# Making the first head's query and key pieces during the second layer norm, and spreading the second routing over attention iterations 0 to 5

### What does this kernel compute?

```python
xn = _layernorm(x)
# attention
qs, ksem = heads(xn @ wq_sem), heads(xn @ wk_sem)
qg, kg = _rope(heads(xn @ wq_geo)), _rope(heads(xn @ wk_geo))
g = sigmoid(gate_logit)
scores = g * (qs . ksem) / 8 + (1 - g) * (qg . kg) / 8
attn = softmax(where(causal, scores, -1e9))
out = (attn @ v) @ wo
# experts
logits = xn @ gate_w.T                      # 60 experts
weights, sel = top_k(softmax(logits), 4)    # 4 of them for each token
sparse = sum over chosen experts of weight * (silu(gate) * up) @ w2.T
shared = shared expert * sigmoid(xn @ shared_gate_w.T)
x = x + out + shared + sparse
```

### What does the change do?

The first head's pieces 0 and 1 are made between the groups of the second layer norm, pieces 2 and 3 behind them, in banks 6 and 7 by turns. The float32 transposed tokens lie in two buffers, one for each batch. The first scores wait for two pieces and not four, and the router's groups 2 and 3 run behind them. Every step of the routing gets a place in the attention iterations: maxima and indices in 0, the hot table in 1, sum and scan in 2, ranks in 3 (in two parts, both in bank 7), slots in 3 to 5, table and weights in 5. The second pair of heads is therefore written out ahead of the loop. Scatters run from iteration 6 on, two in each of iterations 6, 7 and 28 to 31. The rsqrt of layer norm group 3 stands behind the first rotation on GpSimd.

```diff
...
+            four(1, False)
+            with eng.Fori(2, PAIRS_H - 1) as hp:
...
-        FIRST_BANK = (6, 7, 0, 1)
+        FIRST_BANK = (6, 7, 6, 7)
+        RANK_EXPERTS = ((0, 28), (28, E1))
+        def router(pe, q):
+            pe.wait_ge(s_xnT1, q + 1)
+            for i in range(q * GT, (q + 1) * GT):
+                for c in range(DC):
+                    last = pe.matmul(ps[:, 4 + q // 2, (i % 8) * (E1 + 1):(i % 8 + 1) * (E1 + 1)],
+                                     xnT1[q // 2][:, c, (i % 8) * P:(i % 8 + 1) * P], rw1[:, c, :], start=c == 0, stop=c == DC - 1)
+            last.then_inc(R1.logits_ready, 1)
+        def take_logits(act, half):
+            act.wait_ge(R1.logits_ready, 2 * half + 2)
+            act.copy(R1.logit[:, 8 * half:8 * half + 8, :], ps[:, 4 + half, 0:8 * (E1 + 1)]
+                     .rearrange("p (i e) -> p i e", e=E1 + 1)).then_inc(s_logit, 1)
...
-            pe.wait_ge(s_xnr, NG)
-            pe.wait_ge(s_split, 2)
-            for p in range(2, 4):
-                query_key(pe, p, 0, 0, FIRST_BANK[p])
-            route_pe(pe, R1)
-            pe.wait_ge(s_ql, 4)
+            pe.wait_ge(s_xnT1, NG - 1)
+            pe.wait_ge(s_ql, 2)
             scores(0, 0, 0)
+            pe.wait_ge(s_xnT1, NG)
             scores(0, 1, 0)
-            pe.wait_ge(s_rank, 1)
-            pe.wait_ge(s_split, NG)
+            for q in range(2, 4):
+                router(pe, q)
+            def ranks(part):
+                e0, e1 = RANK_EXPERTS[part]
+                c0 = 0 if part else E1
+                pe.wait_ge(s_e7, piece_fill(1, 1, 1 + part))
+                if part == 0:
+                    pe.wait_ge(R1.m_ready, 1)
+                    pe.matmul(ps[:, 7, 0:E1], ones_b[:], R1.cum[:, :, NT - 1], start=True, stop=True)
+                o = ps[:, 7, c0:c0 + (e1 - e0) * NT]
+                pe.matmul(o, before[:], R1.m[:, e0:e1].rearrange("p e i -> p (e i)"), start=True, stop=False)
+                pe.matmul(o, ones_b[:], R1.cumx[:, e0:e1].rearrange("p e i -> p (e i)"), start=False, stop=True).then_inc(R1.ranks_ready, 1)
             def body(hp, c, last):
                 it, pair = 4 * hp + c, 2 * hp + c // 2
                 b, hh = c // 2, c % 2
                 next_b = ((c + 1) % 4) // 2
                 for qt in range(8):
+                    if first(it) and qt < 2:
+                        pe.wait_ge(s_logit, qt + 1)
+                    if first_heads(hp) and c == 1 and qt in (0, 4):
+                        pe.wait_ge(s_split, 3 + qt // 4)
                     transposes(it, qt)
                     if qt < 6:
                         scores(it, qt + 2, hh)
                     elif not last:
                         scores(it, qt + 2, 1 - hh)
+                    if first_heads(hp) and c == 3:
+                        if qt in (3, 5):
+                            ranks(qt // 2 - 1)
+                        if qt in (4, 6):
+                            pe.wait_ge(s_rank, qt // 2 - 1)
...
+        def first_rounded(act, p):
+            act.wait_ge(s_rot, p + 1)
+            act.copy(qkr[:, 0, p % 2, (p // 2) * 512:(p // 2 + 1) * 512], t1[:, p % 2, :]).then_inc(s_qr, 1)
...
+            def round_tokens(q):
+                act.wait_ge(s_xnT1, q + 1)
+                act.copy(xnr[:, :, q * 512:(q + 1) * 512], xnT1[q // 2][:, :, (q % 2) * 512:(q % 2 + 1) * 512]).then_inc(s_xnr, 1)
             exp_tile(0, 0, 0)
             exp_tile(0, 1, 0)
+            take_logits(act, 1)
             def body(hp, c, last):
                 it, pair, hh = 4 * hp + c, 2 * hp + c // 2, c % 2
...
                             take_output(qt)
                     elif qt < 6 or not last:
                         exp_tile(it, qt + 2, hh)
+                    if first(it):
+                        if qt == 0:
+                            rounded(3, 3, 0)
+                        if qt in (1, 3):
+                            round_tokens(2 + qt // 2)
+                    elif first_heads(hp) and c < 3:
+                        if c == 1 and qt == 0:
+                            act.wait_ge(s_top, 2)
+                        softmax_sums(8 * (c - 1) + qt)
+                    elif first_heads(hp) and qt == 1:
+                        act.activation(R1.weight[:, :, 0:K1], R1.weight[:, :, 0:K1], ACT.Exp).then_inc(s_w1a, 1)
+                        act.activation(R1.weight[:, :, K1], R1.logit[:, :, E1], ACT.Exp, scale=-1.0).then_inc(s_w1a, 1)
...
+        def route1_top(v, half):
+            v.wait_ge(s_logit, half + 1)
+            for i in range(8 * half, 8 * half + 8):
+                last = v.max(R1.top[:, i, :], R1.logit[:, i, 0:E1])
+            step1(v, last)
+        def route1_index(v, half):
+            for i in range(8 * half, 8 * half + 8):
+                last = v.max_index(R1.idx[:, i, :], R1.top[:, i, :], R1.logit[:, i, 0:E1])
+            step1(v, last)
+        def route1_gaps(v):
+            v.tensor_scalar(neg_top[:], R1.top[:, :, 0], -1.0, None, ALU.mult).then_inc(s_top, 1)
+            v.tensor_tensor(R1.weight[:, :, 0:K1], R1.top[:, :, 0:K1], R1.top[:, :, 0:1].to_broadcast([P, NT, K1]),
                             ALU.subtract).then_inc(s_top, 1)
...
+            step1(v, v.tensor_copy(idx_b[:], R1.idx[:, :, 0:K1].rearrange("p i k -> p k i")))
+        def route1_hot(v, k):
+            step1(v, v.tensor_tensor(R1.hot[:, k], iota_b[:].unsqueeze(2).to_broadcast([P, E1, NT]),
+                                     idx_b[:, k].unsqueeze(1).to_broadcast([P, E1, NT]), ALU.is_equal))
+        def route1_marks(v, k):
+            step1(v, v.tensor_tensor(R1.m[:], R1.m[:] if k > 1 else R1.hot[:, 0], R1.hot[:, k], ALU.add))
...
+        def route1_ranks(v, part):
+            e0, e1 = RANK_EXPERTS[part]
+            v.wait_ge(R1.ranks_ready, part + 1)
+            if part == 0:
+                step1(v, v.tensor_scalar(R1.cnti[:], ps[:, 7, 0:E1], float(P - 1), None, ALU.add))
+                step1(v, v.tensor_scalar(R1.cnti[:], R1.cnti[:], 7, None, ALU.arith_shift_right))
+                step1(v, v.tensor_copy(R1.tiles[:], R1.cnti[:]))
+                step1(v, v.tensor_tensor_scan(R1.upto[:], R1.ecmp[:], R1.tiles[:], 0.0, ALU.mult, ALU.add))
+                step1(v, v.tensor_tensor(R1.base[:], R1.upto[:], R1.tiles[:], ALU.subtract))
+                step1(v, v.tensor_scalar(R1.base[:], R1.base[:], float(P), None, ALU.mult))
+            c0 = 0 if part else E1
+            v.tensor_tensor(R1.rank[:, e0:e1], ps[:, 7, c0:c0 + (e1 - e0) * NT].rearrange("p (e i) -> p e i", i=NT),
+                            R1.base[:, e0:e1].unsqueeze(2).to_broadcast([P, e1 - e0, NT]), ALU.add).then_inc(s_rank, 1)
+        def route1_slots(v, k):
+            if k == 0:
+                v.wait_ge(s_rank, 2)
+            step1(v, v.tensor_tensor(R1.prod[:], R1.rank[:], R1.hot[:, k], ALU.mult))
+            step1(v, v.tensor_reduce(R1.slotf[:, k, :], R1.prod[:].rearrange("p e i -> p i e"), AX.X, ALU.add))
...
+        def first_turned(dve, p):
+            dve.wait_ge(s_a7, p + 1)
+            w(dve, s_ql, p - 1)
+            dve.tensor_tensor(t1[:, p % 2, :], ps[:, FIRST_BANK[p], :], rope_t[:, 0, (p // 2) * 512:(p // 2 + 1) * 512], ALU.mult).then_inc(s_e7, 1)
+        def first_rest(dve, p):
+            dve.wait_ge(s_qr, p + 1)
+            o = (slice(None), 0, p % 2, slice((p // 2) * 512, (p // 2 + 1) * 512))
+            dve.tensor_tensor(qkl[o], t1[:, p % 2, :], qkr[o].bitcast(F32), ALU.subtract).then_inc(s_ql, 1)
...
             dve.wait_ge(s_mask, 2)
             max_tile(0, 0, 0)
             max_tile(0, 1, 0)
+            rest(2, 2, 0)
...
-                    if first_heads(hp) and c < 2 and qt in (3, 7):
-                        route1_slots(dve, routed, 2 * c + qt // 4)
-                    if first_heads(hp) and c == 1 and qt == 7:
-                        route1_table(dve, routed)
-                    if first_heads(hp) and c == 2 and qt == 1:
-                        weights1(dve)
+                    if first(it):
+                        if qt == 0:
+                            rest(3, 3, 0)
+                        if qt == 1:
+                            route1_top(dve, 0)
+                        if qt == 2:
+                            token_differences(dve, 2)
+                        if qt == 3:
+                            route1_index(dve, 0)
+                        if qt == 4:
+                            token_differences(dve, 3)
+                        if qt == 5:
+                            route1_top(dve, 1)
+                        if qt == 6:
+                            route1_index(dve, 1)
+                        if qt == 7:
+                            route1_gaps(dve)
+                    if first_heads(hp) and c == 1 and qt % 2 == 1:
+                        route1_hot(dve, qt // 2)
+                    if first_heads(hp) and c == 2:
+                        if qt in (1, 3, 5):
+                            route1_marks(dve, qt // 2 + 1)
```

(191 more changed lines are left out.)

69 lines of the change are left out of this document (9 added, 60 removed).

### What did one profiled run look like?

How to read it: one execution, slowest core, us unless ns; L and a number is a source line. 1 busy time by engine, 2 the same in 40 slices (tenths; PEclk the granted TensorE clock), 3 DMA queues, 4 the chain that set the end, 5 groups by cost and what they waited for, 6 DMA issues and landing times.

```text
span 1844.3 us, 33782 instructions
## 1 busy us (share of the span) xinstructions
PE 1699.6 (92%) x9274; PEld 1369.8 (74%) x9274; DVE 1197.1 (65%) x2422; ACT 1017.9 (55%) x2287; POOL 774.8 (42%) x789
## 2 busy tenths in 40 slices
PE   5399989448999999999999999999997999999998
PEld 2265656347888888888888888888886777777787
DVE  4799973677876676766666767667663434334487
ACT  3599944145666666656666665666563444444322
POOL 1489861432444444444434343444440233222374
PEclk9599999669999999999999999999998999999999
DMA  4652239500000000000000000000103999999633
GB/s 147 250 229 107 98 115 284 169 1 7 26 27 7 27 15 12 20 21 18 22 6 26 15 9 23 17 10 23 44 8 117 294 316 317 322 317 319 204 110 97
DMA packets 100411, 193.38 MB, mean 105 GB/s; under 512 B 15460, under 2 KB 59748, under 8 KB 97748
## 3 DMA queue, kind: packets, MB, share of 16 engines
q1 hardware_dynamic: 58836, 108.76, 18.7%
q0 software_dynamic: 17152, 47.67, 8.1%
q10 hardware_dynamic: 24336, 35.98, 5.8%
HBM read 140.84 MB, written 51.51 MB: 104 GB/s over the span
## 4 chain that ended last, share of the span: by engine, by line
PE 76%; DVE 10%; issue 5%; ACT 4%; DMA 3%; ACTq 1%; POOL 1%; SPq 0%; DVEq 0%; POOLq 0%
PE ps L861 11%; PE ps L924 10%; PE ps L863 10%; PE ps L862 9%; PE ps L586 9%; PE ps L603 7%; PE ps L1822 5%; PE ps L914 5%; PE ps L1816 3%; PE ps L577 2%; PE ps L594 2%; ACT sw L990 1%; DVE t L1228 1%; DVE otl L1236 1%; DVE negmax L1216 1%
## 5 line engine op out<-in xcount | busy, mean ns | idle before, releaser
L1331 POOL TENSOR_TENSOR sw<-sw,rope_t 64x512 f32<-64x512 f32 x128 | 164.7, 1287 | 534.5 <-ACT sw L990 501.6
L1015 ACT ACTIVATE pb<-ps,negmax 128x128 f32<-128x128 f32 (+7 forms) x256 | 190.9, 746 | 154.9 <-DVE negmax L1216 153.3
L924 PEld LDWEIGHTS ps<-pt,v 128*128 128x128 f32 x1280 | 242.1, 189 | 40.8 <-DVE xr L1244 2.6
L924 PE MATMUL ps<-pt,v 128*128 128x256 f32 (+1 forms) x1280 | 270.5, 358 | 2.1 <-DVE xr L1244 2.0
L554 POOL DMA_DIRECT2D w2r<-in_w x148 | 77.2, 522 | 321.4 <-PE ps L603 274.6
L1002 ACT COPY pt<-ps 128x512 f32<-128x512 f32 (+3 forms) x384 | 171.6, 484 | 57.6 <-PE ps L914 41.4
L1216 DVE TENSOR_REDUCE negmax<-ps 128x1 f32<-128x128 f32 (+7 forms) x256 | 194.0, 758 | 8.8
L637 DVE SCALAR_TENSOR_TENSOR ga<-th,ps 128x176 f32<-128x176 f32 x148 | 49.9, 337 | 227.1 <-ACT th L618 227.1
L1334 POOL TENSOR_TENSOR t<-t,sw 64x512 f32<-64x512 f32 x128 | 165.9, 1296 | 26.2 <-POOL sw L1331 15.3
L586 PE MATMUL ps<-w13r,xt 128*128 128x352 f32 x496 | 169.5, 464 | 0.0
L914 PE MATMUL ps<-ident,pb 128*128 128x128 f32 x1152 | 167.6, 273 | 0.6 <-ACT pb L1015 0.6
(11 more groups left out here) (230 smaller groups left out, 4026.4 us busy)
## 6 DMA issues: line engine op xcount, KB each, us to landing
w13r<-in_w SPq DMA_DIRECT2D x124, 352.0 KB, 5.6
w2r<-in_w POOLq DMA_DIRECT2D x148, 176.0 KB, 6.0
result<-yy ACTq DMA_DIRECT2D x148, 128.0 KB, 4.9
crow<-c_rows SPq DMA_DIRECT2D x32, 512.0 KB, 3.6
t<-sorted SPq DMA_DIRECT2D x124, 128.0 KB, 5.3
sorted<-zeros ACTq DMA_DIRECT2D x15, 1024.0 KB, 16.9
hc<-in_w SPq DMA_DIRECT2D x24, 352.0 KB, 6.1
wraw<-in_wqk SPq DMA_DIRECT2D x16, 256.0 KB, 2.7
```

Of the source, the lines that this page charges most:

```text
L924: last = pe.matmul(ps[:, 6, c0:2 * P], v[:, j, hd], pt[g % 2][:, j, c0:2 * P], start=j == 0, stop=j == 2 * g + 1)
L1015: act.activation(pb[:, qt % 2, 0:cols], ps[:, bank:bank + 2, :].rearrange("p a n -> p (a n)")[:, 0:cols], ACT.Exp, bias=negmax[:, par, qn: ...
```

### What were the times without the change?

| what | value |
|---|---|
| median of 3 runs | 1854.69 us (1849.87 to 1855.93) |
| profiled execution, its own time | 1845.97 us |
| span in the profile | 1844.3 us |
| mean granted TensorE clock | 0.961 |
| TensorE busy | 1699.6 us, 92% |
| VectorE busy | 1197.1 us, 65% |
| ScalarE busy | 1017.9 us, 55% |
| GpSimd busy | 774.8 us, 42% |

### What happened to the run time?

Run time went down by 1.1%.

| what | before | after |
|---|---|---|
| median | 1855.29 us (1849.87 to 1855.93, 4 runs) | 1830.15 us (1823.76 to 1839.14, 4 runs) |
| ratio to before | | 0.9888, 95% interval 0.9856 to 0.9919 |
| profiled execution, its span | 1844.3 us | 1837.4 us |
| mean granted clock | 0.961 | 0.975 |
| PE, DVE, ACT, POOL busy | 1699.6, 1197.1, 1017.9, 774.8 us | 1702.5, 1191.6, 1015.8, 778.6 us |

The kernel is 25.1 us faster by the medians; the ratio 0.9888 is 20.8 us, and its interval 15.0 to 26.7 us.

What follows compares the result with a forecast made beforehand. TensorE was taken to set the pace in attention, but to idle ahead of it while VectorE makes the second routing. 31 us gained less 12.5 given back made 18.5 us faster: 1836 us, range 1824 to 1849.

Steps and rivals of the forecast that it cites:

- 31 us for this: Ahead of attention: first scores near 386 us with only two rotated pieces needed, about 31 us less in front.
- the right wait: Ahead of attention: rank matmuls start 21.18 us late at 411.21 us, while VectorE makes the second routing.
- a clock that stays high: In front of the first scores: 1 or 2 of the 31 us gained come from the clock staying high.
- The 5 us for maxima, indices and differences: Iteration 0 takes 11 us of VectorE work (maxima, indices, two differences) where slack is little: 5 us lost.
- its total: About 28 us of VectorE work moves into iterations 0 to 5; 12 us of slots were already in 0 and 1.
- The wait for the ranks: In iteration 3, waiting for the ranks costs about 1.5 us.
- The bursts: Bursts of ScalarE sums and VectorE table steps, hot step and scan standing before a row maximum, cost 4 us.
- The doubled scatters: Two scatters in each of the last four iterations cost 2 us.
- 31 less 12.5: Whole kernel: 31 us gained in front less 12.5 us given back, so 18.5 us faster.

### Why was the prediction right, and where its terms were not?

The prediction was 1836 us with a range of 1824 to 1849; measured were 1830.15 us. It said faster, and by 18.5 us; the medians say 25.1, the traces 22.4 up to the last swap of the attention. (A piece is a quarter of the queries and keys of one head; each piece has a swap, two ScalarE copies. The first swap is that of the first piece made in iteration 0, the last swap the last one of the attention.)

- **Main cause.** The first scores start 34.3 us earlier, counted from the first transposes of the second layer norm, and the first swap of iteration 0 is 33.4 us earlier. The prediction had 31 us for this and named the right wait: TensorE idle for 21.18 us while VectorE makes the routing. With the routing, and the copies and differences that it needs, put back in front of the first row maximum, 22.8 of the 33.4 us are lost, and the kernel takes 1844.4 us, 0.9965 of before (interval 0.9937 to 0.9993), where the changed kernel took 0.9888. The other 10.7 us are what stays with the early pieces; with the pieces alone made behind the last transposes, the first swap came 9.4 us later.
- **The clock.** The prediction gave 1 or 2 us to a clock that stays high. What it gave between before and after no run isolates. An estimate from the two traces: from the first scores to the first swap it is 7.2 us before, six of them at a granted clock of 0.50, and 8.1 after, 3.7 of which are router instructions that before had elsewhere; so the rest took about 2.8 us less. What a longer wait would have taken was tried. With the first scores waiting for four pieces and not two, they came 4.6 us later, but the first swap came 9.0 us later, since TensorE idled 5.74 us and ran the next 32 router instructions in 6.92 us and not 3.68, at 1.2 GHz. With useless matmuls in that wait they took 3.68 us again, and from the first scores to the first swap it was 7.1 us and not 12.5. So a delay of the scores in which the clock falls costs about twice its length in this kernel, and the changed kernel, with 0.67 us of wait in front of them, escaped it. The Trainium skill says in "TensorE: Matmul & The Clock Gate", Part 1, that the slow level is the default and that activity releases it; the traces agree: granted clock 0.66 over 20 us with the idle time, 1.00 with the matmuls in it.
- **Given back in iteration 0.** The 5 us for maxima, indices and differences were far too much; it is 0.9 us (32.6 against 31.7). The change also takes two slot steps of 2.9 us out of that iteration (such a step gives the slots of one of the four choices), which the prediction had counted only in its total. Iterations 1 and 2 give back nothing (0.0 and -1.4 us), though the hot table and the sums stand in them.
- **Given back in iterations 3 to 5.** The wait for the ranks was put at 1.5 us; iteration 3 is 3.3 us longer, 2.6 us of it in three waits around bank 7. The bursts were put at 4 us over all iterations; iterations 4 and 5 alone are 5.1 us longer. Each slot step is 2.9 us on VectorE, and at query tiles 1 and 5 it delays the output difference behind it until TensorE stands still for 1.0 to 2.05 us. Moved to tiles 3 and 7 the same steps cost 3.2 us less. The price is also not fixed: in a second execution of the changed kernel behind the same two waits of 2.05 us the granted clock was at 0.50 and not at 1.00 for a short stretch, and iterations 4 and 5 were 8.1 us longer than before and not 5.1.
- **The doubled scatters.** The prediction took 2 us for them in the last four iterations; iterations 28 and 29 are as long as before (33.8 and 27.9 us), and from the first swap of iteration 30 to the last swap it is 25.5 us in both. Nothing was lost up to there.
- **A term that was missing.** Behind iteration 6, another 3.1 us are lost at the loop's jumps back, where before ScalarE and after VectorE stands still for 2 to 3 us with no wait shown; behind VectorE's two stops TensorE waits 1.5 to 1.6 us in each of four bodies. With the routing put back in front VectorE stops only once a body, TensorE does not wait, and the bodies take 123.3 us and not 124.8. The Trainium skill says in "Runtime: NRT & Kernel Launch", Instruction fetch mechanics, that a taken branch to code outside the pages held forces a fetch. The traces fit that and do not prove it: 96 more TensorE instructions ahead of the loop raised the instruction queue from 36 to 72 packets and a body of four iterations from about 124.8 us to between 127.3 and 128.6. Part of that is the clock: TensorE stood still for 2.7 to 3.1 us at the jump and began again at a granted clock of 0.50, and two kernels without these instructions and with 36 packets (first scores behind four pieces; pieces behind all transposes) each have a single body of 127.7 us, with a TensorE wait of 2.87 us and the same fall of the clock. Why VectorE stops twice where ScalarE stopped once was not tried.

Summed, 31 less 12.5 was forecast, and 33.4 less 11.1 came: too much was given to iteration 0 and the scatters, about as much as was missing in 3 to 5 and at the loop. So the total was better than its parts, and its nearness is in part luck. The medians' further 2.7 us lie within the interval. The difference of the profiled spans, 6.9 us, is 22.4 us of attention less 13.5 of the second expert stage, 1.6 of a later first transpose and 0.4 at the end, and that stage took 331.2 and 324.6 us in two executions of the same code. Before it took 317.7 in its only profile; whether the change lengthens the stage at all is open.

Undoing either half, the routing's leaving or the pieces' early place, costs 13.0 and 13.4 us up to the last swap (1007.7 and 1008.1 against 994.7), more together than the 22.4 that both gain. Part of that is not their own. The loop bodies differ by kernel, and each of the two traces has a fall of the clock in iteration 4 or 5 that the profile after does not have (1.5 us), the second also one longer TensorE wait behind a jump (3.0 us). Against the changed kernel's second execution (997.0) it is 10.7 and 11.1 us. What each would bring alone on the kernel before was not measured.

### What carries over to other kernels?

Work of another engine that the main engine waits for in front of a loop was paid in full here, and inside the loop only in part: the routing's leaving gained 22.8 us in front, and 5.0 came back in iterations 0 to 3; with all parts of the change it was 33.4 against 11.1. Try a long step at several places: the same 2.9 us step cost TensorE waits of 2.05 and 1.01 us at query tiles 1 and 5, and of 0.91, 0.61 and none above the usual at tiles 3 and 7. Why one place costs less than another was not tried by itself. Look at the granted clock behind every wait of TensorE: in two kernels the first scores came 4.6 and 4.8 us later and the first swap 9.0 and 9.4, since the matmuls between them ran at the low clock, and a wait of 2.05 us cost 1.5 us more in seven cases of twelve.

### What did the runs show of the hardware that was not expected?

- 32 router instructions took 3.68 us at a granted clock of 1.00 and 6.92 us behind an idle time of 3.78 or 5.74 us. Behind 0.67 us of idle time the clock had stayed.
- Between 1.3 and 3.1 us of idle time in the attention it went both ways. Behind waits of 1.3 to 1.6 us the granted clock stayed at 1.00; behind waits of 2.05 us it fell to 0.50 in seven cases of twelve, two of them in a second execution of code that kept 1.00 in the first; behind waits of 2.7 to 3.1 us it fell in all six. Each fall behind a wait of 2.05 us made its iteration 1.5 us longer.
- With 96 instructions more in straight-line code ahead of a loop four of its five bodies were about 3 us longer, part of it by the clock, and the engine that stops at the jump changed: ScalarE 3.0 us before, VectorE 2.2 and 2.2 us after, TensorE 2.7 to 3.1 us and in three bodies VectorE 1.1 to 1.7 us with the useless matmuls.
- The second expert stage, in which the transfers ran at 297 to 321 GB/s (in the stretches 1500 to 1600 and 1600 to 1700 us), took 317.7 to 331.2 us over eight profiles. That is as much as half of the gain measured here, and a comparison of two single spans has it in full. The profiles do not separate what the execution and what the kernel adds; the same code gave 331.2 and 324.6 us.
